# Cross attention: maxima one chunk later between the next chunk's projections, values of three or four key tiles together

## What was changed

A chunk's eight maxima matmuls move one chunk later, in pairs between the projections of the next chunk (for the last chunk: of the first chunk of the next batch); the shift of a batch moves behind the first key projection of the uses that follow. The lead does the first chunk of batch 1 too, between maxima of batch 0. The products of probabilities and values run in four groups a batch (three tiles before the slots of tiles 3, 6 and 9, four before that of tile 0 of the next batch), where they ran in seven groups (of two tiles, and the last tile alone). The ring of probabilities pT grows from four to five tiles, and that of k2 shrinks from three to two buffers.

```diff
--- before.py
+++ after.py
@@ -98,7 +98,7 @@
     ctx, V, x1, ident = s["ctx"], s["V"], s["x1"], s["ident"]
     HG = 4
     PAIRS = H // 2
-    PTR, QR, K2R, LEAD = 4, 3, 3, 2
+    PTR, QR, K2R, LEAD = 5, 3, 2, 2
     cH = sb("cH", [P, 2, KT, 512], F32R)
     cL = sb("cL", [P, 2, KT, 512], F32R)
     kHL = [sb(f"kHL{i}", [P, HG, TK + 1], F32R) for i in range(2)]
@@ -129,7 +129,7 @@
     v1 = V[1].rearrange("p t h e -> p (t h e)")
     xnT = v1[:, 0:KT * TOK].rearrange("p (k t) -> p k t", k=KT)
     wq = v1[:, KT * TOK:KT * TOK + KT * 4 * P].rearrange("p (k g f) -> p k g f", k=KT, g=4)
-    qD = pT
+    qD = pT[:, 0:HG, :]
     onehotb = near.rearrange("p a k -> p (a k)")[0:PARTS * BUCKETS, 0:NEAR + TQ - 1]
     m16 = m8[0:B, :]
     stats = s["stats2"]
@@ -160,28 +160,38 @@
     s_full, near_added, exp_out, pv_done = sem("s_full"), sem("near_added"), sem("exp_out"), sem("pv_done")
     o_copied, o_norm = sem("o_copied"), sem("o_norm")
 
+    def projected(j, c):
+
+        yield (j, c, "K", 0), 1.3
+        yield (j, c, "V", 0), 1.0
+        yield (j, c, "K", 1), 1.3
+        if len(CHUNKS[c]) > 2:
+            yield (j, c, "V", 1), 1.0
+
     def uses_of(j):
 
-        for c in range(NC):
-            yield (j, c, "K", 0), 1.3
-            yield (j, c, "V", 0), 1.0
-            yield from (((j, c, "A", p), 0.8) for p in range(2))
-            yield (j, c, "K", 1), 1.3
-            yield from (((j, c, "A", p), 0.8) for p in range(2, 4))
-            if len(CHUNKS[c]) > 2:
-                yield (j, c, "V", 1), 1.0
-            yield from (((j, c, "A", p), 0.8) for p in range(4, PAIRS))
-        yield from (((j, 0, "S", i), 0.6) for i in range(2))
-
-    def projections(c):
-        return [(0, c, "K", 0), (0, c, "V", 0), (0, c, "K", 1)] + [(0, c, "V", 1)] * (len(CHUNKS[c]) > 2)
+
+        for c in range(1, NC + 1):
+            wide = list(projected(j, c) if c < NC else projected(j + 1, 0) if j + 1 < B else ())
+            narrow = [((j, c - 1, "A", p), 0.8) for p in range(PAIRS)]
+            yield from wide[0:1]
+            if c == 1 and j > 1:
+                yield from (((j - 1, 0, "S", i), 0.6) for i in range(2))
+            for n in range(1, 4):
+                yield from narrow[2 * n - 2:2 * n] + wide[n:n + 1]
+            yield from narrow[6:8]
+        if j == B - 1:
+            yield from (((j, 0, "S", i), 0.6) for i in range(2))
+
+    def projections(c, j=0):
+        return [use for use, _ in projected(j, c)]
 
     def maxima(c):
         return [(0, c, "A", p) for p in range(PAIRS)]
 
     def mixed(wide, narrow):
 
-        return [x for n in range(len(wide)) for x in wide[n:n + 1] + narrow[2 * n:2 * n + 2]]
+        return [x for n in range(4) for x in wide[n:n + 1] + narrow[2 * n:2 * n + 2]]
 
 
     MASK = [("mask", 0)]
@@ -189,8 +199,8 @@
     QUERY = [[("query", 2 * g + half) for g in range(HG)] for half in range(2)]
     NEARK, NEARQ = [("dT", i) for i in range(4)], [("dN", i) for i in range(4)]
     lead = (MASK + projections(0) + NEARK + projections(1)[:1] + TURN[0] + projections(1)[1:] + NEARQ + QUERY[0]
-            + projections(2) + TURN[1] + mixed(QUERY[1], maxima(0)) + mixed(projections(3), maxima(1)) + maxima(2) + maxima(3)
-            + [(0, 0, "S", i) for i in range(2)])
+            + projections(2) + TURN[1] + mixed(QUERY[1], maxima(0)) + mixed(projections(3), maxima(1))
+            + mixed(projections(0, 1), maxima(2)) + maxima(3) + [(0, 0, "S", i) for i in range(2)])
     ahead = [use for use in lead if len(use) == 2]
 
     FIRST, LAST = -LEAD, NKT * B + 5
@@ -240,7 +250,8 @@
     def values_in(g):
 
         t = g % NKT
-        return [n for n in ((g - 1,) if t == 0 else (g - 2, g - 1) if t % 2 == 0 else ()) if is_slot(n)]
+        tiles = range(g - 4, g) if t == 0 else range(g - 3, g) if t in (3, 6, 9) else ()
+        return [n for n in tiles if is_slot(n)]
 
     def k2_unit(g):
 
@@ -584,7 +595,7 @@
 
     def lead_splits(use):
 
-        return [use[1] + 1] if use[2:] == ("K", 0) else []
+        return [use[0] * NC + use[1] + 1] if use[2:] == ("K", 0) else []
 
     with nc.Block() as block:
         @block.sync
@@ -616,6 +627,7 @@
                 sp.wait_ge(q_out, 4 * half + 4)
                 sp.dma_start(s["q_store"].ap()[:, :, c], qD[:, :, c]).then_inc(q_stored, 16)
                 sp_chunk(sp, 4 + half)
+            sp_chunk(sp, 6)
             for g in range(FIRST, NKT * B):
                 if is_slot(g + 2) and batch_tile(g + 2)[1] % 2 == 0:
                     sp_keys(sp, g + 2)
@@ -643,6 +655,7 @@
             pool_split(pool, 4)
             pool_mask(pool, 1)
             pool_query_hi(pool, 1)
+            pool_split(pool, 5)
             for g in range(FIRST, NKT * B):
                 for x in splits(g):
                     pool_split(pool, x)
```

## The program it belongs to

```python
q = (dst @ Wq.T).reshape(B, T_q, H, D_K)          # dst: layer norm of x, (16, 64, 256)
k = (src @ Wk.T).reshape(B, T_k, H, D_K)          # src: ctx_1024, (16, 1601, 256)
v = (src @ Wv.T).reshape(B, T_k, H, D_K)
scores = jnp.einsum('bqhd,bkhd->bhqk', q, k) + rel_bias[:, rp_bucket][None]
scores = jnp.where(mask, scores, -1000000000.0)
attn = jax.nn.softmax(scores, axis=-1)
out = jnp.einsum('bhqk,bkhd->bqhd', attn, v).reshape(B, T_q, H * D_K)
x = x + out @ Wo.T
```

## The kernel as it stood

| what | before |
|---|---|
| median of 3 runs | 1419.54 us (1414.04 to 1419.86) |
| profiled execution | 1420.67 us, span 1418.8 us |
| TensorE matmul (PE) busy | 1318.5 us (93% of the span) |
| VectorE (DVE) busy | 966.5 us (68%) |
| ScalarE (ACT) busy | 848.6 us (60%) |
| GpSimd (POOL) busy | 633.2 us (45%) |
| one batch of the loop, 630 us from 150 to 780 us over 13 reciprocals of line 485 | 48.5 us |
| DMA of k2 (192 issues of 128 KB), median from issue to landing | 2.4 us |
| DMA of a whole context chunk (32 issues of 512 KB) | 4.5 us |

### Profiler output for the unedited kernel

How to read it: one execution, slowest core, us unless ns; L and a number is a source line. 1 busy time by engine, 2 the same in 40 slices (tenths; PEclk the granted TensorE clock), 3 DMA queues, 4 the chain that set the end, 5 groups by cost and what they waited for, 6 DMA issues and landing times. The chain is left out here.

```text
span 1418.8 us, 35940 instructions
## 1 busy us (share of the span) xinstructions
PE 1318.5 (93%) x14426; PEld 1134.4 (80%) x14426; DVE 966.5 (68%) x2482; ACT 848.6 (60%) x1562; POOL 633.2 (45%) x502
## 2 busy tenths in 40 slices
PE   6889999999999999999999967758979999999997
PEld 5578988898898889888988846646868888888885
DVE  7466676667757776777677425325978888888887
ACT  4357767767777777677777736655634444444442
POOL 2624343443334333433342014332147776777764
PEclk9989999999999999999999968768989999999998
DMA  4423323233323333232222241000011011110000
GB/s 128 121 50 81 79 75 80 74 78 79 83 72 79 77 78 77 61 99 77 63 74 63 56 171 62 2 1 1 1 60 61 1 60 60 60 38 23 1 1 30
DMA packets 70293, 86.47 MB, mean 61 GB/s; under 512 B 18304, under 2 KB 56944, under 8 KB 68848
## 3 DMA queue, kind: packets, MB, share of 16 engines
q1 hardware_dynamic: 70128, 84.18, 21.4%
HBM read 54.78 MB, written 3.15 MB: 41 GB/s over the span
## 5 line engine op out<-in xcount | busy, mean ns | idle before, releaser
L458 ACT ACTIVATE pT<-ps,mcols 128x512 f32<-128x512 f32 (+1 forms) x416 | 309.1, 775 | 94.1 <-PE ps L391 56.6
L514 POOL TENSOR_TENSOR cL<-ctx,cH 128x512 fp32r<-128x512 f32 (+1 forms) x64 | 122.9, 1921 | 441.1 <-ACT cH L417 359.3
L470 DVE TENSOR_TENSOR kHL<-ps,kHL 64x512 fp32r<-64x512 f32 (+2 forms) x256 | 146.7, 573 | 191.0 <-ACT kHL L430 186.5
L477 DVE CUSTOM_DVE_ANT_0 ps<-ps,mneg 128x512 f32<-128x512 f32 (+1 forms) x384 | 231.9, 650 | 33.7 <-PE ps L354 31.3
L390 PE MATMUL ps<-qh,kHL 128*128 128x256 f32 (+1 forms) x832 | 218.9, 286 | 0.1
L391 PE MATMUL ps<-q,k 128*128 128x256 f32 (+1 forms) x832 | 214.5, 281 | 0.0
L354 PE MATMUL ps<-kHL,qh 128*128 128x512 f32 (+2 forms) x512 | 174.7, 374 | 8.8 <-issue 5.2
L1498 ACT ACTIVATE f_part<-late_ps,f_gate 128x256 f32<-128x256 f32 x256 | 107.4, 471 | 112.1 <-PE late_ps L1608 112.1
L1457 POOL TENSOR_TENSOR f_acc<-f_acc,f_part 128x512 f32<-128x512 f32 x128 | 165.4, 1292 | 14.5 <-ACT f_part L1498 14.5
L1515 DVE SCALAR_TENSOR_TENSOR f_vh<-late_ps,f_gate,f_vh 128x128 f32<-128x128 f32 x448 | 157.2, 351 | 21.0 <-PE late_ps L1580 0.8
L390 PEld LDWEIGHTS ps<-qh,kHL 128*128 128x128 f32 (+1 forms) x832 | 153.7, 185 | 8.1 <-ACT pT L458 1.6
(11 more groups left out here) (201 smaller groups left out, 2923.9 us busy)
## 6 DMA issues: line engine op xcount, KB each, us to landing
k<-kHL SPq DMA_DIRECT2D x192, 128.0 KB, 2.4
ctx<-in_ctxT SPq DMA_DIRECT2D x32, 512.0 KB, 4.5
vraw<-in_vw SPq DMA_DIRECT2D x8, 1024.0 KB, 5.1
oraw<-in_ow SPq DMA_DIRECT2D x8, 1024.0 KB, 7.1
ctx<-in_ctxT SPq DMA_DIRECT2D x16, 321.0 KB, 4.0
ctx<-in_ctxT SPq DMA_DIRECT2D x16, 256.0 KB, 4.2
m<-in_mask SPq DMA_DIRECT2D x16, 200.1 KB, 4.1
q_store<-pT SPq DMA_DIRECT2D x2, 1024.0 KB, 4.9
```

Of the source, the lines that this page charges most:

```text
L458: act.activation(pT[0:kw, g % PTR, c], psS[0:kw, u % 3, :], ACT.Exp, bias=s["mcols"][0:kw, 1, t, b:b + 1], scale=s["mcols"][0:kw, 0, t, b: ...
L470: v.tensor_tensor(kHL[par][other, 2 * i + g, k0:k0 + w], bank(n)[rows, 0:w], kHL[par][rows, 2 * i + g, k0:k0 + w].bitcast(F32), ALU.subtra ...
L477: v.tensor_tensor_reduce(bank(n)[:, 0:w], bank(n)[:, 0:w], bias, 1.0, -3e38, ALU.add, ALU.max, mx[:, par, i, c:c + 1]).then_inc(maxed, 1)
```

## Forecast, written ahead of the run

TensorE was taken to bound the kernel, so only time lost between matmuls could be won: gains of 10, 10 and 2 us make 22 us, against 4 us for new waits, giving 1401 us likeliest, range 1391 to 1417 us.

## Timing with the edit

Change in run time: +2.8%.

The changed kernel takes 1458.09 us (median; 1455.8 to 1460.15) against 1419.7 us before: a ratio of 1.028, 95% interval 1.0247 to 1.0313. It is slower by 38 us, where 1401 us and at most 1417 us were forecast.

The account below looks back on a forecast made before the run.

Parts of the forecast that it names:

- the 4 us for new waits: Set against the gains: value blocks of 2 us and more interrupt ScalarE's and VectorE's supply, and the k2 ring is shorter; 4 us.
- The loss that it named as the strongest: At key pairs, TensorE waits some 2 us for k2 copies in all 16 batches: 32 us lost, about 1430 us; slower 0.10.
- The value groups: At group entry and exit TensorE loses 0.2 us; seven groups a batch become four, saving about 10 us over 16 batches.
- The maxima's own wait: A chunk's fifth maxima matmul waits for the second key projection's low half; removing this saves about 0.7 us x 15, 10 us.
- The lead: From 71 to 150 us TensorE idles 5.5 us; the next batch's first projections fill some of the maxima's waits, 2 us.

## Review

### Why the prediction was wrong

**The main cause.** The change made the kernel 38 us slower because the new order of maxima collides, once a batch, with the denominators of the softmax. Their matmul takes one of four PSUM banks, and VectorE then runs a reciprocal of 1.75 us and a multiply of 1.77 us; the new order puts maxima behind them on VectorE. TensorE waited 34.3 us in that slot and at the start of the next, over the batches from 150 to 830 us (19.5 at key projections, 9.1 at value projections, 5.7 at maxima). With the denominators (and the output projection behind them) moved one slot later, so that a key projection follows them, and nothing else altered, the changed kernel took 1414.5 us in place of 1458.1. In the new order the larger value groups added to the loss only while this collision stood: with the seven groups put back alone the changed kernel took 1449.8 us, 8 us less.

**Half of it was the multiply's length.** In the new order GpSimd's subtraction for the low part of the queries (2.36 us) runs beside the multiply, which takes 1.77 us; it takes 0.42 us when GpSimd is idle, and took 0.74 before, where it met only the end of that subtraction. With the subtraction alone moved three slots later the kernel took 1437.9 us, 20.2 less, and the key projections' waits fell from 19.5 to 1.1 us.
The Trainium skill, page "SBUF — State Buffer", section "SBUF: two separate sides", says that a VectorE operation with two inputs in SBUF and a GpSimd operation that reads SBUF exclude one another for the length of the whole instruction. The trace agrees: GpSimd's operation ran from 498.38 us to 500.74, and the multiply, with both inputs in SBUF, started at 499.25 and ended only at 501.01.

**The other half was order and ring.** The remaining 23 us (1437.9 to 1414.5 us, the multiply at 0.42 us in both) went with the denominators' place. Whether the maxima's turn on VectorE or the bank in the ring weighs more in it was not separated; the waits that were left name the bank (5.7 us for the reciprocal's, 10.7 us for a key projection's low half).

**The step that failed: the 4 us for new waits.** The prediction set 4 us against its gains, for longer value blocks and the shorter k2 ring. It counted which waits the old order had, and not which work the new order puts next to the denominators, whose slot the diff leaves where it was. In place of the 4 us one collision there cost 43.6 us (1458.1 to 1414.5 us when the denominators moved). The loss that it named as the strongest, a wait for the k2 copies of some 32 us, did not come: TensorE waited 3.0 us for them in the whole changed kernel.

**The value groups: the edges were right, the gain was not.** Three groups fewer a batch were to save 3 x 0.2 us. The edges are there (0.09 us in front, 0.11 us behind, for three tiles as for two), but no time followed. In the old order four groups alone made the kernel slower, 1461.3 against 1420.1 us: a value group of 1 us had stood in front of the shift, another one maxima matmul ahead of a chunk's fifth, and without them the shift and that fifth waited 0.96 and 1.40 us a batch. In the new order with the denominators moved, four groups took 1414.5 us and seven 1412.5 us (0.9958 and 0.9942 of the kernel before, with intervals that overlap), and two batches 94.67 and 94.70 us; where the saved edges went in that pair is not shown, though waits of 2.4 us for maxima appear only with four.
The Trainium skill, page "TensorEngine Tiling (Array Packing)", section "Key Properties", says that a change of the tiling mode drains TensorE. The edges in the trace would fit it: about 0.1 us each way around the value matmuls, which use 17 columns of the array between matmuls that use 128. No run here shows the tiling mode, so that such a drain is the cause of the edges is not shown.

**The maxima's own wait went, and another came.** The fifth maxima matmul of a chunk no longer waits for the low half of the keys, as predicted. But a maxima matmul two places behind the shift now waits for the low half of a key projection four places ahead in the ring: 0.4 us of idle time a batch, 5.2 us in all, where the profile before lists 2.4 us for the old wait. In the change as it was made, nothing is left of the 10 us that this term was to bring. With the denominators one slot later and seven groups the new order took 1412.5 us against 1421.2 for the kernel before (ratio 0.9942, 0.9924 to 0.9959): there some 9 us came, though which waits gave them was not separated.

**The lead gave nothing.** It was to hide 2 us of projections in TensorE's idle time; the idle time from 71 to 150 us rose from 5.5 to 8.3 us, and the first reciprocal came 4.9 us later. What part of this is work merely moved there was not measured.

### What to carry to other kernels

Where a queue of small uses shares a ring of banks with rare, long ones, look first at what a new order puts directly behind the long one, on the engine that empties the banks: here one slot decided 44 us, and in the old order the same move cost 9 us. Work that seems only to interrupt may cover a wait, so before it is merged, read what starts right behind each piece of it. An operation's length in one order is no constant: check what the neighbouring engine does at that time.

### What was not expected of the hardware

The multiply of 128x256 on VectorE took 0.42 us alone, 0.74 us beside the end of a GpSimd operation and 1.77 us beside most of it, in every batch from 150 to 760 us. A reciprocal of the same size took 1.75 us each time, with or without GpSimd at work.
